# The causal mask of a chunked scan: from a TensorE matmul into a ScalarE clamp and a GpSimd product

**Trace summary.** One profiled execution on the slowest core, in us unless ns is written; L12 is line 12 of the kernel. 1 busy time (PEld: TensorE's weight loads), 2 busy tenths in 40 slices (PEclk: granted clock), 3 DMA queues, 4 the chain that ended last, 5 costly groups with the idle time before them and its releaser, 6 DMA issues.

```text
span 5373.9 us, 76236 instructions
## 1 busy us (share of the span) xinstructions
PE 4811.9 (90%) x20834; PEld 2332.6 (43%) x20834; DVE 3426.5 (64%) x5932; ACT 2689.7 (50%) x4718; POOL 1796.8 (33%) x2200
## 2 busy tenths in 40 slices
PE   5999799998799879999879987999987998799997
PEld 3333444444433344444443334444444333444443
DVE  4553688784455378878445537888844553787884
ACT  2444466663344456566334445656523443565652
POOL 2000355454200135555320013555532001355553
PEclk9999799999799979999979997999997999899998
DMA  2000000000100000000000000000000000000000
GB/s 88 0 0 0 3 17 14 28 14 26 36 0 0 0 3 17 14 27 14 28 34 0 0 0 5 14 18 24 15 29 32 0 0 0 5 14 22 20 20 32
DMA packets 35583, 82.80 MB, mean 15 GB/s; under 512 B 4640, under 2 KB 4864, under 8 KB 34304
## 3 DMA queue, kind: packets, MB, share of 16 engines
q1 hardware_dynamic: 35328, 79.91, 4.4%
HBM read 46.34 MB, written 25.17 MB: 13 GB/s over the span
## 4 chain that ended last, share of the span: by engine, by line
PE 65%; DVE 13%; issue 13%; ACT 5%; POOL 2%; DMA 1%; DVEq 0%; ACTq 0%; SPq 0%; POOLq 0%
PE ps L460 16%; PE ps L623 10%; PE ps L610 8%; PE ps L433 5%; PE ps L545 4%; PE ps L444 4%; PE ps L407 3%; DVE ps L1559 2%; PE ps L710 2%; PE ps L705 2%; DVE arena L1689 2%; PE ps L675 1%; DVE arena L1643 1%; ACT arena L1156 1%; PE ps L723 1%
## 5 line engine op out<-in xcount | busy, mean ns | idle before, releaser
L460 PE MATMUL ps<-arena 128*97 128x512 f32 x2048 | 1057.9, 600 | 45.4 <-ACT arena L1143 45.4
L1143 ACT ACTIVATE arena<-ps 128x512 f32<-128x512 f32 x1024 | 604.3, 596 | 832.0 <-PE ps L444 829.8
L1559 DVE SCALAR_TENSOR_TENSOR ps<-arena,vec,ps 128x512 f32<-128x512 f32 x1344 | 915.1, 749 | 53.1 <-ACT ps L1049 47.6
L1490 DVE TENSOR_REDUCE maxes<-ps 128x1 f32<-128x512 f32 x896 | 592.1, 687 | 440.7 <-PE ps L407 436.8
L871 ACT ACTIVATE arena<-ps 128x384 f32<-128x384 f32 x768 | 373.0, 486 | 702.6 <-PE ps L676 492.8
L1408 POOL TENSOR_TENSOR x_sample<-x_sample,arena 128x512 f32 x96 | 121.6, 1267 | 1657.2 <-ACT arena L1134 1657.2
L545 PE MATMUL ps<-x_sample,w_in 128*128 (+2 forms) x1344 | 627.0, 605 | 4.9 <-ACT arena L1035 1.9
L1296 POOL TENSOR_TENSOR arena<-arena 128x384 f32<-128x384 f32 x256 | 292.0, 1141 | 792.0 <-ACT arena L871 792.0
L623 PE MATMUL ps<-arena,w_out 128*128 128x512 f32 x1152 | 526.7, 608 | 20.9 <-DVE arena L1899 20.9
L610 PE MATMUL ps<-x_sample,w_in 128*128 (+1 forms) x1152 | 523.2, 598 | 0.0
L460 PEld LDWEIGHTS ps<-arena 128*97 128x97 f32 x2048 | 326.3, 165 | 368.2 <-ACT arena L1143 167.0
(11 more groups left out here) (202 smaller groups left out, 7320.1 us busy)
## 6 DMA issues: line engine op xcount, KB each, us to landing
out<-x_sample SPq DMA_DIRECT2D x96, 256.0 KB, 2.0
x_sample<-x SPq DMA_DIRECT2D x96, 256.0 KB, 3.1
w_in<-win SPq DMA_DIRECT2D x4, 2496.0 KB, 11.9
arena<-arena SPq DMA_DIRECT2D x64, 128.0 KB, 2.4
x_sample<-x SPq DMA_DIRECT2D x3, 2048.0 KB, 12.4
arena<-wproj SPq DMA_DIRECT2D x4, 576.0 KB, 4.4
w_out<-wout SPq DMA_DIRECT2D x1, 1152.0 KB, 18.5
kf<-consts SPq DMA_DIRECT2D x1, 619.0 KB, 16.8
```

Source lines behind the costliest of these rows:

```text
L460: mm = nc.tensor.matmul(ps[0:97, bass.ds(out_bank(qb), 1), :].rearrange("p a n -> p (a n)"), v_t[:, st - 1, :], p_sb[:, (st - 1) % 4, :], ...
L1143: nc.scalar.activation(p_sb[:, st % 4, :], ps[:, st % 2, :], ACT.Exp, scale=QK ** -0.5).then_inc(s["exps"], 1)
L1490: V.tensor_reduce(maxes[:, n // NB, n % NB:n % NB + 1], ps[:, 2 + n % 2, :], AX.X, ALU.max)\
L1559: ins = V.scalar_tensor_tensor(shaped(acc[:, t, :], ROWS, W) if last else bank, pre[:, t, dy:dy + ROWS, dx:dx + W], vec[:, V_CW + 9 * t + ...
```

**Timings so far.**

| | before |
|---|---|
| median of 3 runs | 5375.62 us (5369.95 to 5380.03) |
| profiled execution, its own time | 5375.66 us |
| its span | 5373.9 us |
| PE busy | 4811.9 us (90%) |
| DVE busy | 3426.5 us (64%) |
| ACT busy | 2689.7 us (50%) |
| POOL busy | 1796.8 us (33%) |

**Computes.**

```python
dA_cs = jnp.cumsum(dA, axis=2)
Lmat = jnp.exp(dA_cs[:, :, :, None, :] - dA_cs[:, :, None, :, :])
causal = jnp.tril(jnp.ones((CHUNK, CHUNK), bool))
att = jnp.einsum('bcihn,bcjhn->bcijh', Ch, Bh) * Lmat * dtc[:, :, None, :, :]
att = jnp.where(causal[None, None, :, :, None], att, 0.0)
y_intra = jnp.einsum('bcijh,bcjhp->bcihp', att, xc)
```

**Modification.** The second matmul of e0 and e1 is gone. ScalarE clamps the exponents in PSUM, in place, as Relu of their negative (new semaphore clamped), and then takes the exponential with scale -1, so that nothing above the diagonal exceeds 1. A new item m of GpSimd multiplies the product of B and C of a chunk with the triangle of ones (new semaphore small_masked), and VectorE's att waits for that. The tables of all four engines are rewritten; the items in them are the same but for m and for how the 48 convolution taps (c) are grouped.

```diff
-        small_mm small_copied xt_mm xdt_ready e_mm exp_done xw_ready cd_ready sdec_ready att_ready
+        small_mm small_copied small_masked clamped xt_mm xdt_ready e_mm exp_done xw_ready cd_ready sdec_ready att_ready
-        PE_AT = ("s e0 a0 x e1 m1 e2 a1 Z0",
-                 "e0 x y d e1 w e2 Z1 a6",
-                 "s x e0 y e1 a2 e2 a3 w Z2 Z3",
-                 "e0 x a4 e1 e2 y Z4 w a5",
-                 "s e0 y R e1 x w e2",
-                 "e0 x y e1 w z0 e2 z1",
-                 "s e0 Z5 y e1 w x e2 T z2 z3",
-                 "x e0 z4 z5 e1 y o0 e2 w",
+        PE_AT = ("s e0 a0 x e1 m1 e2 a1 d Z0",
+                 "e0 y x e1 w a6 Z1 e2",
+                 "s e0 y e1 a2 x Z2 e2 Z3 a3 w",
+                 "e0 x Z4 a4 e1 y e2 w a5",
+                 "s e0 y x e1 R e2 w",
+                 "e0 y e1 z0 e2 x w z1",
+                 "Z5 s x e0 y e1 w T z2 e2 z3",
+                 "e0 z4 z5 x e1 y w o0 e2",
-            if par == 2:
-                mm = nc.tensor.matmul(bank, kb[0:R3, B_SEL:B_SEL + P], diag, start=True, stop=True)
-            else:
-                nc.tensor.matmul(bank, cs_neg[0:R3, par, tok], diag, start=True, stop=False)
-                mm = nc.tensor.matmul(bank, kb[:, B_ID:B_ID + P],
-                                      kb[:, B_BIG:B_BIG + CH].unsqueeze(1).broadcast_to([P, HP, CH]),
-                                      start=False, stop=True)
-            mm.then_inc(s["e_mm"], 1)
+            left = kb[0:R3, B_SEL:B_SEL + P] if par == 2 else cs_neg[0:R3, par, tok]
+            nc.tensor.matmul(bank, left, diag, start=True, stop=True).then_inc(s["e_mm"], 1)
-            dst = grow[:, d, :, :] if par == 2 else decay[:, d, par, :, :]
-            nc.scalar.activation(dst, shaped(ps[:, 2, 0:HP * CH], HP, CH), ACT.Exp).then_inc(s["exp_done"], 1)
+            bank = shaped(ps[:, 2, 0:HP * CH], HP, CH)
+            if par == 2:
+                nc.scalar.activation(grow[:, d, :, :], bank, ACT.Exp).then_inc(s["exp_done"], 1)
+                return
+            nc.scalar.activation(bank, bank, ACT.Relu, scale=-1.0).then_inc(s["clamped"], 1)
+            act.wait_ge(s["clamped"], ONE + 2 * NU * G + 2 * u + par + 1)
+            nc.scalar.activation(decay[:, d, par, :, :], bank, ACT.Exp, scale=-1.0).then_inc(s["exp_done"], 1)
-        ACT_AT = ("h p0 p1 e0 e1 a0 k0 e2 s q0 a1 q1 Z0",
-                  "k1 e0 q2 e1 p2 d p3 p4 e2 Z1",
-                  "q3 e0 q4 q5 s e1 a6 p5 a2 p6 e2 k2 a3 p7 f k3",
-                  "k6 e0 e1 Z2 l e2 v0",
-                  "a4 Z3 v1 r e0 v2 s e1 Z4 e2 v3 a5",
-                  "e0 e1 z0 e2 k4 k5 z1",
-                  "s Z5 e0 e1 v4 v5 T e2 z2 z3 v6 n0 z4",
-                  "n1 e0 v7 z5 e1 n2 e2 n3",
-                  "S0 S1 n4 n5 n6 S2 S3 S4 S5 n7 S6")
+        ACT_AT = ("h e0 p0 e1 a0 e2 q0 s p1 q1 a1 p2 k0",
+                  "Z0 k1 e0 e1 q2 p3 p4 p5 e2",
+                  "Z1 e0 p6 d a6 q3 k6 s e1 a2 p7 k2 e2 q4 Z2 a3 k3 Z3",
+                  "q5 f e0 e1 a4 Z4 v0 e2 v1 r",
+                  "l e0 v2 s e1 e2 v3 a5",
+                  "e0 e1 z0 k4 v4 e2 v5 k5",
+                  "z1 e0 s T Z5 e1 n0 z2 n1 e2 v6 z3",
+                  "S0 e0 z4 z5 n2 e1 e2 n3",
+                  "v7 S1 S2 n4 n5 n6 S3 S4 S5 S6 n7")
+        def mask_pool(pool, G, c):
+
+            pool.wait_ge(s["small_copied"], ONE + NC * G + c + 1)
+            nc.gpsimd.tensor_tensor(small[:, c % 2, 0:P], small[:, c % 2, 0:P], kf[:, K_TRI:K_TRI + CH],
+                                    ALU.mult).then_inc(s["small_masked"], 1)
+
-        POOL_AT = ("k c x s q1",
-                   "x c s",
-                   "x q2 c q3 s q4 q5",
-                   "v0 c x v1 s",
-                   "c x v2 s v3",
-                   "c x s y0",
-                   "v4 y1 c x v5 v6 s",
-                   "c v7 y2 x s",
-                   "y3")
+        POOL_AT = ("k c m x s",
+                   "c q1 x s",
+                   "q2 m x q3 c q4 q5 s v0",
+                   "c x s v1",
+                   "m c x v2 s y0",
+                   "v3 c v4 x s",
+                   "m v5 v6 c x y1 y2 s",
+                   "c x s",
+                   "v7 y3")
+                    elif k == "m":
+                        mask_pool(pool, G, u // 2)
-            dve.wait_ge(s["small_copied"], ONE + NC * G + c + 1)
+            dve.wait_ge(s["small_masked"], ONE + NC * G + c + 1)
-        DVE_AT = ("x m t",
-                  "c5 y w x t",
-                  "c11 x y t w c1",
-                  "x c8 t y w f r",
-                  "c3 y x t n0 n1 c2 w c1 n2 n3 n4",
-                  "n5 y c1 w x g0 b1 t g1 b2 p b0 c1",
-                  "x c3 y t g2 g3 c2 w g4",
-                  "g5 x c7 y w t o0",
-                  "c3 y w o1 o2")
+        DVE_AT = ("m x t",
+                  "c4 y w x t c6",
+                  "c5 x y c2 t w",
+                  "c5 x t y w",
+                  "c6 r f y x n0 t n1 w n2 n3 n4",
+                  "n5 c4 y x w t",
+                  "g0 g1 p c3 b0 c1 y g2 x g3 t w c5 g4",
+                  "g5 x y c2 w b2 t c4 o0",
+                  "y c1 b1 o1 w o2")
```

**Outcome.** New time over old: 0.9921, so faster.

The changed kernel takes 5328.86 us (median of 4 runs, 5327.38 to 5331.95) against 5374.82 us (4 runs beside them): 46 us less, a ratio of 0.9921 with a 95% interval of [0.9907, 0.9934].

The account below looks back on a forecast made before the run. The prediction took TensorE to bound the second layer's stage, busy 88.8 of about 94 us a block. Removed matmuls save 84 us, less about 20 for new waits, is 64 us: 5312 us, range 5265 to 5375.

Parts of the forecast that it names:

- 512 matmuls hold TensorE for 84 us, and all of that leaves the path: Second layer's scan: each removed 384-column matmul occupies TensorE about 0.165 us; 84 us in all, 2.6 us per block.
- e2: Item in TensorE's order, not a run or forecast term: a matmul whose ScalarE exponentials GpSimd multiplies by C for y.
- A quarter of the gain, 20 us, is lost to new waits behind the clamp: TensorE waits 1.3 us for matmul, clamp and exponential before refilling the one PSUM bank; about 20 of 84 us lost.
- The new orders put long items behind e0 and e1, which should hide the chain of matmul, clamp and exponential: On TensorE, 24 small matmuls of y, 1.75 us, follow nearly each e0, longer items e1; should hide the 1.3 us latency.
- The rival: TensorE's 128 and 182 waits for ScalarE's exponentials each grow 0.49 us: 152 us back against 84, 5444 us; slower, chance 0.19.
- No reloads of tables: On ScalarE, copies and scalings already stand between exponentials without many table loads, 56 in the run; no reloads expected.
- GpSimd's product does not set the pace: GpSimd gets 128 products of 0.46 us, 1.8 us a block, and does not set the pace by its sum.

**Why the forecast was right in direction, and why the sum was a coincidence.**

The main cause first. The change makes the kernel 46 us faster: in the new orders the 512 mask matmuls that are gone bring 44 us, the orders by themselves 16, and the clamp takes back 17. The clamp is that cheap only because the new orders hide it: the same clamp, product and removed matmul in the old orders took 5431.31 us, 1.16% slower than the kernel before; in the new orders they make it 0.79% faster. In per cent of the time before, and in us of 5376:

| | old orders | new orders |
|---|---|---|
| mask as a matmul (old orders: the kernel before) | 0 | -0.29% (-16 us) |
| matmul gone, GpSimd's product in, no clamp | -0.54% (-29 us) | -1.11% (-60 us) |
| and the clamp (new orders: the change) | +1.16% (+62 us) | -0.79% (-42 us) |

The medians of the change's own runs give 46 us for the last entry; the interval of its ratio is 36 to 50 us.

- **"512 matmuls hold TensorE for 84 us, and all of that leaves the path": the price was right, the path was not; this term was mis-sized.** The spacing of 0.17 us stood in the trace before and after. But with the matmul taken out of the new orders, GpSimd's product in and no clamp, the time fell by 0.82%, 44 us. In a steady block 2.64 us of matmuls went, the block got 1.31 us shorter, and TensorE's waits grew from 3.2 to 4.5 us: it arrived sooner at VectorE's split of the cumulative sums and at GpSimd's c_dec (e2's exponentials times C, which y reads), which had not become faster. From the matmul of e2 through ScalarE's exponential and c_dec to y it is 2.08 us with the mask matmul and 2.09 without. A TensorE busy for 88.8 of 94 us looked like the only limit; it was the limit in part of the eight units, and in the others it was only nearly so. (The 94 us were read from a window longer than a block: 475 matmuls, where a block has 452 and takes 90.9 us at a full clock.)
- **"A quarter of the gain, 20 us, is lost to new waits behind the clamp": about right.** With the clamp taken out of the changed kernel the time fell from a ratio of 0.9921 to 0.9889, 17 us. In the steady blocks the clamp costs 0.2 us of 88.9; most of the rest lies in the first block of each sample, which has no work of a previous block between its items: 74.0 to 74.3 us without the clamp, 75.7 to 78.3 us with it. In the third sample, where both ran at a granted clock of 0.84, the block is 1.5 us longer and TensorE's waits grow by 1.4 us, from 16.6 to 18.0. In the other three the waits hardly differ (16.8 against 16.4 us in the first sample), but the clock is 0.78 instead of 0.85, and TensorE is busy for 61.2 instead of 57.3 us. So the forecast had the size, but a large part of the cost is a lower clock and not a wait.
- **"The new orders put long items behind e0 and e1, which should hide the chain of matmul, clamp and exponential": the hiding is right, and it decides the result.** In the old orders TensorE's wait for the exponentials rose from 54 to 132 us with the clamp, and the clamp cost 91 us; in the new orders the wait rose from 40 to 79, and the clamp cost 17. In a steady block at a full clock the clamp costs 1.95 us in the old orders (91.68 against 89.73) and 0.2 in the new; in the last two blocks of the samples 40 us in all against none; in the first blocks about the same in both, 16 and 15 us in all (blocks cut here at their first c_dec). The tables of the four engines were only ever changed together, so that it is TensorE's items behind e0 and e1 that do it, and not ScalarE's new order, is not shown.
- **"If each wait for ScalarE grows by a pass, the kernel is slower, 5444 us": the direction came true in the old orders, at 5431.31 us, but the figure was luck.** The rival counted 310 waits of one pass each, 152 us. These counts (128 and 182) hold the waits of weight loads too; the matmuls themselves waited 48 and 42 times, which by the same rule makes 44 us, less than the 84 saved. What happened instead: in the old orders the waits became more, 220 instead of 88, the clamp cost 91 us and not 152, and the matmul's removal brought 29 us and not 84.
- **That the new orders gain by themselves was not in the sum.** With the mask left as a matmul they bring 16 us: steady blocks of 90.0 instead of 90.9 us, and, in the profiled run, none of the blocks of 92.3 and 94.2 us, at a clock of 0.98 and 0.96, that the kernel before had. So the forecast of 64 us was 84 less 20; the parts measured are 44 for the matmul, 16 for the orders and 17 back for the clamp, some 43 us by the ratios. One term was 40 us too large, and one of 16 us was missing.
- **"No reloads of tables": true of the clamp, not of the whole.** No load stands at the clamp's line. But the new ScalarE order puts exponentials between the first SiLU of a block and the others, and the loads at SiLU's line rose from 32 to 60 (at the exponential's from 56 to 60), of 1.28 us each; the new orders alone, with the mask as a matmul, have the same 60 and 60. What these loads cost was not measured apart.
- **"GpSimd's product does not set the pace": right.** Without it the changed kernel took 5333.03 us, a ratio of 0.9927 [0.9910, 0.9943] against 0.9921 [0.9907, 0.9934], which is no difference.

**What to carry to other kernels.**

Work taken off an engine that is busy 95% of a stretch is worth its full length only where no other engine is close behind; list the waits of that engine in the stretch and ask which of them grow when it arrives sooner (here half of 2.64 us a block). A chain that leaves the engine and comes back to it keeps its length, and the work that is gone may only have filled it. Before an operation is moved into a chain through one buffer (matmul, clamp, exponential, next matmul in the same bank), ask what the engines' orders put between the two uses: the same clamp cost 91 us or 17 us by the orders alone, so the move and the order are one change and are to be tried together. Look at the stage's edges apart from its steady blocks: the clamp's cost lay mostly in the first block of each sample in the new orders, and in the old ones nearly half of it in the last two. When waits are counted for an estimate, count those of the matmuls apart from those of their weight loads.

**What the runs showed of the hardware.**

A lower granted clock made blocks of the same work longer. In the old orders without GpSimd's product one block took 94.15 us at a mean clock of 0.96 and the next 91.29 at 1.00, with 436 matmuls in each. In the first of them the clock fell to 0.50 (1.2 GHz of 2.4) in a stretch of 5 us in which TensorE was busy throughout, behind two stretches in which it was busy 3.72 and 3.17 of 5 us. But the next block has the same two stretches, and there the clock stayed at 1.00. So idle gaps of 1 to 2 us stood ahead of the fall, but they do not bring it by themselves, and what decided between the two blocks is not shown. The Trainium skill (TensorE: Matmul & The Clock Gate, part 1) says that the gate has two levels, set by how busy the engine has lately been. The stretches of 0.50 and 1.00 agree with the two levels; how busy the engine had been in such stretches does not tell these two blocks apart.

Blocks like the longer one also stood in the profiled run of the kernel before (94.15 us at 0.96 beside 90.93 at 1.00). In that of the changed kernel the second to sixth blocks of each sample took 88.0 to 89.1 us, but for two of 90.05 and 89.35 us at a clock of 0.95. This goes with a kernel that got slower by taking work out: without GpSimd's product the old orders took 5453.22 instead of 5431.31 us, with fewer waits (262 instead of 274 us) and a shorter block at a full clock (91.3 instead of 91.7 us), but at a mean clock of 0.929 instead of 0.936.
